# One language-model layer: front and attention of one sequence in each body, and the first expert unit's Gelus behind the exponential of the keys

### Which function is being tuned?

```python
def reference(x, byte_emb, ngram_emb, ngram_gates, W_enc, b_enc, Wq, Wk, Wv, Wo, Wr, W1, b1, W2, b2):
    # x: (8, 256) bytes; embedding: a row of the byte table beside six hashed n-gram rows
    byte_embeds = byte_emb[x]
    for i, n in enumerate((3, 4, 5, 6, 7, 8)):
        idx = _ngram_hash(x, n, 25000)
        acc[:, :s - n + 1] += ngram_emb[i][idx] / n * sigmoid(ngram_gates[i])
    h = concatenate([byte_embeds, acc / 6]) @ W_enc.T + b_enc          # (8, 256, 128)
    # causal linear attention, 8 heads, a second-order feature map of 16 features
    z = _layernorm(h)
    q, k, v = taylor(z @ Wq.T), taylor(z @ Wk.T), z @ Wv.T
    kv_cum, k_cum = cumsum(k * v), cumsum(k)
    h = h + ((q . kv_cum) / (q . k_cum + 1e-12)) @ Wo.T
    # experts choose tokens: each of 8 takes its 1024 best of 2048
    z = _layernorm(h)
    probs = softmax(z @ Wr, axis=0)
    vals, idx = top_k(probs.T, 1024)
    out_e = gelu(z[idx] @ W1 + b1) @ W2 + b2
    return h + zeros.at[idx].add(vals * out_e)
```

### Which lines change?

Each body now holds the front and the attention of sequence n and the tail of n-1; only the first half of the row sums of n+1 is done early. TensorE begins a body with the transposes of the attention of n-1. Loops are unrolled, and the gathers take their offsets from the index tile itself. The spreading products are gone: the keys are copied twice with a mask by even and odd heads, and the scores are fp32 products over 32 rows, two heads at a time; one Square serves two heads. The row sums of a sequence wait for its gathers in three groups. At the end of the front, no Gelu and no rounding copy of unit 0 stands ahead of the exponential of the keys on ScalarE; TensorE's key work comes ahead of the third hidden product, and VectorE begins the search ahead of unit 0's low parts. Below is the core of the diff; of removed runs of more than three lines, which stand in the kernel above, only the first line is shown.

```diff
+ROW_GROUPS = ((0, 0, NG), (1, 0, 4), (1, 4, NG))
...
-        def steps(eng, front_only, body, tail_only):
...
+        def steps(body, tail_only):
+            for n in range(BATCH):
+                body(n)
             tail_only()
...
-            def gather(n, par):
...
+            def gather(n, group):
+                a, first, end = ROW_GROUPS[group]
+                for k in range(first, end):
+                    nc.gpsimd.indirect_dma_start(
+                        rows[:, n % 2, a * NG + k, :], None, table,
+                        bass.IndirectOffsetOnAxis(ap=index[:, n * HALVES + a, k:k + 1], axis=0))\
+                        .then_inc(rows_landed[n % 2][group], 16)
             for group, ((first, end), _) in enumerate(HASH_GROUPS):
                 pool.wait_ge(s["index_ready"], group + 1)
-                for a in range(HALVES):
-                    for k in range(first, end):
+                for row_group, (a, low, high) in enumerate(ROW_GROUPS):
+                    for k in range(max(first, low), min(end, high)):
                         nc.gpsimd.indirect_dma_start(
                             rows[:, 0, a * NG + k, :], None, table,
                             bass.IndirectOffsetOnAxis(ap=index[:, a, k:k + 1], axis=0))\
-                            .then_inc(rows_landed[0][a], 16)
...
+                            .then_inc(rows_landed[0][row_group], 16)
+            for n in range(1, BATCH):
+                if n >= 2:
+                    pool.wait_ge(s["sums_mm"], n - 1)
+                for group in range(len(ROW_GROUPS)):
+                    gather(n, group)
...
             def square(n, g):
-                if used(n * 2):
...
+                if n:
+                    act.wait_ge(s["o_mm"], 2 * (n - 1) + g // 2 + 1)
+                act.wait_ge(s["s_mm"], 4 * n + g + 1)
+                nc.scalar.activation(probs[:, g, :, :], psum[:, score_bank(g):score_bank(g) + 2, 0:3 * P],
+                                     ACT.Square, bias=1.0, scale=0.25).then_inc(s["sq_ready"], 1)
...
-            def qk_high(n):
+            def qk_copies(n):
                 act.wait_ge(s["qk_mm"], n + 1)
-                if used(n):
...
+                if n >= 2:
+                    act.wait_ge(s["s_mm"], 4 * (n - 1))
+                nc.scalar.activation(qk[:, n % 2, 0, :], ps_qk[:, 0, :], ACT.Copy).then_inc(s["qk_ready"], 1)
+                for odd in range(2):
+                    nc.scalar.activation(qk[:, n % 2, 1 + odd, :], ps_qk[:, 1, :], ACT.Identity,
+                                         scale=head_mask[:, odd:odd + 1]).then_inc(s["qk_ready"], 1)
...
-            def front_only():
...
+            def body(n):
+                if n:
+                    yt_copy(n - 1)
+                copy_sums(n)
+                root(n, 0, "stats_ready", "std_ready")
+                if n == 0:
+                    act.wait_ge(s["diags"], 1)
+                else:
+                    root(n - 1, 1, "stats2_ready", "std2_ready")
+                xt_copy(n)
+                qk_copies(n)
                 square(n, 0)
-                spread_copy(n, 2)
-                if front:
-                    root(n + 1, 0, "stats_ready", "std_ready")
                 square(n, 1)
-                spread_copy(n, 3)
...
+                if n:
+                    x2_copies(n - 1)
                 square(n, 2)
-                if front:
-                    xt_copy(n + 1)
                 square(n, 3)
-                if front:
...
+                if n:
+                    log_copy(n - 1)
                 o_copy(n)
-                if front:
...
                 act.wait_ge(s["in_ffn"], 48)
-                gelu(0, 0)
-                log_copy(BATCH - 2)
                 yt_copy(BATCH - 1)
-                gelu(0, 1)
-                high_hidden(0, 0)
                 root(BATCH - 1, 1, "stats2_ready", "std2_ready")
                 nc.scalar.activation(gate_e[:], gate_e[:], ACT.Exp)
-                high_hidden(0, 1)
                 x2_copies(BATCH - 1)
                 log_copy(BATCH - 1)
             for e in range(2):
                 high_weights(e)
-            steps(act, front_only, body, tail_only)
+            steps(body, tail_only)
             act.wait_ge(s["turned_mm"], 1)
             act.wait_ge(s["neg_m_ready"], 1)
             nc.scalar.activation(key[:], ps_turned, ACT.Exp, bias=neg_m[:], accum_out=esum[:])\
                 .then_inc(s["exp_ready"], 1)
-            gelu(0, 2)
...
+            for f in range(FT):
+                gelu(0, f)
+                high_hidden(0, f)
...
-            def qk_low(n):
...
-            def front_only():
...
+            def body(n):
+                tail = Chain("tail_chain", 4 * (n - 1))
+                front = Chain("front_chain", 3 * n)
+                if n:
                     divide(n - 1)
-                if front:
-                    front_norm(n + 1)
+                else:
+                    onehots(0)
+                front_moments(n, front)
+                if n:
+                    tail_moments(n - 1, tail)
+                front_normalise(n, front)
+                if n:
+                    tail_normalise(n - 1, tail)
+                values(n)
                 weigh(n, 0)
                 weigh(n, 1)
-                if sums:
-                    onehots(n + 2)
+                if n:
+                    low_part(n - 1)
                 weigh(n, 2)
-                if tail:
-                    tail_norm(n - 1)
                 weigh(n, 3)
-                if front:
...
+                if n + 1 < BATCH:
+                    onehots(n + 1)
+                if n:
                     maximum(n - 1)
...
+            dve.wait_ge(s["exp_ready"], 1)
             count_candidates(0)
+            for f in range(FT):
+                low_hidden(0, f)
+            dve.wait_ge(s["total_mm"], 1)
+            V.reciprocal(rsum[:], ps_total).then_inc(s["rsum_ready"], 1)
             for u in range(1, HELD_UNITS):
                 step = 2 * (u - FIRST_SEARCH)
...
-            def sum_rows(n, u, par, a):
...
+            def sum_rows(n, group):
+                if n and group == 0:
+                    pe.wait_ge(s["v_ready"], n)
+                a, first, end = ROW_GROUPS[group]
+                pe.wait_ge(rows_landed[n % 2][group], 16 * (end - first) * (n // 2 + 1))
+                for k in range(first, end):
+                    ins = mm(ps_sums[:, half(a)], rows[:, n % 2, a * NG + k, :], gate_diag[:, a, k, :],
                              start=k == 0, stop=k == NG - 1)
-                ins.then_inc(sums_mm[a], 1)
+                if group == len(ROW_GROUPS) - 1:
+                    ins.then_inc(s["sums_mm"], 1)
...
-            def spread(n, g):
...
             def scores(n, g):
-                pe.wait_ge(s["spread_ready"], 4 * n + g + 1)
...
+                pe.wait_ge(s["qk_ready"], 3 * n + 2 + g % 2)
+                if 4 * n + g >= 2:
+                    pe.wait_ge(s["sq_ready"], 4 * n + g - 1)
+                for first in (True, False):
+                    for j in range(2):
+                        r = head_of(g, j) // 2
+                        row = slice(32 * r, 32 * r + 32)
+                        q, k = qk[row, n % 2, 0, :], qk[row, n % 2, 1 + g % 2, :]
+                        bank = psum[:, score_bank(g) + j, :]
+                        if first:
+                            mm(bank.rearrange("p (x q) -> p x q", q=P)[:, 0:3:2, :], k[:, half(0)], q,
+                               start=True, stop=True)
+                        else:
+                            ins = mm(bank[:, P:2 * P], k[:, half(1)], q[:, half(1)], start=True, stop=True)
+                ins.then_inc(s["s_mm"], 1)
...
-            def front_only():
...
+            def body(n):
+                if n == 0:
+                    sum_rows(0, 0)
+                else:
+                    transpose_o(n - 1)
+                sum_rows(n, 1)
+                if n:
+                    transpose_y(n - 1)
+                sum_rows(n, 2)
+                if n:
+                    output_project(n - 1)
+                else:
+                    pe.wait_ge(s["table_ready"], 1)
+                encode(n)
+                transpose_x(n)
+                if n == 0:
+                    pe.wait_ge(s["in_wqkv"], 48)
+                project(n)
+                if n:
+                    transpose_x2(n - 1)
                 scores(n, 0)
-                if tail:
...
                 scores(n, 1)
-                spread(n, 3)
...
+                if n:
+                    router(n - 1)
                 scores(n, 2)
-                if front:
...
+                if n + 1 < BATCH:
+                    sum_rows(n + 1, 0)
+                else:
+                    hidden(0, 0)
                 scores(n, 3)
-                if front:
-                    project(n + 1)
+                if n == 0:
+                    pe.wait_ge(s["in_wo"], 16)
```

(262 more changed lines are left out.)

139 lines of the change are left out of this document (26 added, 113 removed).

### Where does the old version spend its time?

One profiled execution on the slowest core, in us unless ns is written; L12 is line 12 of the kernel. 1 busy time (PEld: TensorE's weight loads), 2 busy tenths in 40 slices (PEclk: granted clock), 3 DMA queues, 4 the chain that ended last, 5 costly groups with the idle time before them and its releaser, 6 DMA issues.

```text
span 372.6 us, 5498 instructions
## 1 busy us (share of the span) xinstructions
PE 316.3 (85%) x1805; PEld 247.3 (66%) x1805; DVE 250.0 (67%) x654; ACT 235.4 (63%) x346; POOL 125.9 (34%) x152
## 2 busy tenths in 40 slices
PE   1076688997997959776799999999999999999994
PEld 0065576685776746554467777777877877777874
DVE  6913245573857695774268897886456699898893
ACT  1211435563654726559388988979988787877750
POOL 5777777777777791000000310402002030120000
PEclk9996989998999978999889999999999999999999
DMA  5511212121111221000000010100751333300003
GB/s 123 167 49 50 52 49 52 49 52 49 49 49 43 53 82 59 1 2 0 0 0 2 1 58 1 56 1 2 269 246 56 113 113 114 113 0 2 0 1 114
DMA packets 13690, 21.34 MB, mean 57 GB/s; under 512 B 2849, under 2 KB 10018, under 8 KB 12578
## 3 DMA queue, kind: packets, MB, share of 16 engines
q1 hardware_dynamic: 10594, 14.74, 11.9%
q0 software_dynamic: 3072, 6.30, 6.5%
HBM read 19.92 MB, written 1.11 MB: 56 GB/s over the span
## 4 chain that ended last, share of the span: by engine, by line
PE 40%; POOL 21%; issue 15%; DVE 15%; ACT 7%; DMA 1%; POOLq 0%; DVEq 0%; ACTq 0%
POOL arena L424 17%; PE psum L1190 11%; PE psum L1192 10%; PE psum L1191 10%; DVE hid_lo L878 4%; POOL arena L434 3%; ACT hid L609 3%; DVE hits L917 2%; ACT hid_hi L617 2%; DVE arena L798 1%; DVE acc L976 1%; PE psum L1115 1%; PE psum L1147 1%; DVE part L966 1%; PE psum L1069 1%
## 5 line engine op out<-in xcount | busy, mean ns | idle before, releaser
L878 DVE TENSOR_TENSOR hid_lo<-hid,hid_hi 128x1024 fp32r<-128x1024 f32 x64 | 81.2, 1272 | 30.5 <-ACT hid_hi L617 30.1
L424 POOL DMA_INDIRECT arena<-in_table,index_b x84 | 81.6, 971 | 29.1 <-issue 23.5
L609 ACT ACTIVATE hid<-psum,b 128x1024 f32<-128x1024 f32 x64 | 71.2, 1114 | 24.0 <-PE psum L1192 23.7
L617 ACT ACTIVATE hid_hi<-hid 128x1024 fp32r<-128x1024 f32 x64 | 67.7, 1059 | 1.7
L449 POOL TENSOR_TENSOR w_lo<-w_in,w_hi 128x512 fp32r<-128x512 f32 x8 | 12.4, 1550 | 165.9 <-ACT w_hi L555 165.8
L1190 PE MATMUL psum<-hid_hi,w_hi 128*128 128x512 f32 x128 | 52.1, 407 | 3.0 <-DVE hid_lo L878 1.8
L1190 PE MATMUL psum<-x_hi,w_hi 128*128 128x512 f32 x128 | 51.4, 402 | 3.1 <-ACT hid L609 3.1
L1069 PE MATMUL psum<-arena 128*128 128x128 f32 x192 | 30.8, 321 | 23.5 <-DMA arena<-in_table,index_b 12.9
L1192 PE MATMUL psum<-x_lo,w_hi 128*128 128x512 f32 x128 | 50.6, 395 | 0.0
L1191 PE MATMUL psum<-x_hi,w_lo 128*128 128x512 f32 x128 | 50.5, 395 | 0.0
L1192 PE MATMUL psum<-hid_lo,w_hi 128*128 128x512 f32 x128 | 50.2, 392 | 0.0
(11 more groups left out here) (171 smaller groups left out, 513.4 us busy)
## 6 DMA issues: line engine op xcount, KB each, us to landing
w_bc<-weights_scratch SPq DMA_DIRECT2D x8, 1024.0 KB, 4.8
w_in<-in_w SPq DMA_DIRECT2D x16, 256.0 KB, 3.1
arena<-in_table,index_b POOLq DMA_INDIRECT x84, 2.6
out<-w_bc SPq DMA_DIRECT2D x4, 256.0 KB, 2.3
w_bc<-in_x_flat SPq DMA_DIRECT2D x1, 512.0 KB, 5.7
arena<-in_table,index POOLq DMA_INDIRECT x12, 3.0
win_i<-in_windows SPq DMA_DIRECT2D x1, 64.0 KB, 1.8
encb<-in_enc_byte_t SPq DMA_DIRECT2D x1, 64.0 KB
```

What stands on the lines that cost most here:

```text
L424: nc.gpsimd.indirect_dma_start(rows[:, par, c, :], None, table, bass.IndirectOffsetOnAxis(ap=index_b[:, par, c:c + 1], axis=0))\
L609: nc.scalar.activation(hid[:, g % HID_SLOTS, :], ps_hid[g % 2], ACT.Gelu, bias=b1[:, u // PARTS, f:f + 1]).then_inc(s["hid_ready"], 1)
L617: nc.scalar.activation(hid_hi[:, f, :], hid[:, g % HID_SLOTS, :], ACT.Copy)\
L878: V.tensor_tensor(hid_lo[:, f, :], hid[:, g % HID_SLOTS, :], hid_hi[:, f, :].bitcast(F32), ALU.subtract).then_inc(s["low_ready"], 1)
```

### How fast was the old version?

| | |
|---|---|
| median of 3 runs | 376.04 us (373.09 to 376.47) |
| profiled execution, span of its records | 374.34 us, 372.6 us |
| TensorE / VectorE / ScalarE / GpSimd busy | 85% / 67% / 63% / 34% of the span |
| mean granted TensorE clock | 0.962 |
| chain that ended last, by engine | PE 40%, POOL 21%, issue 15%, DVE 15%, ACT 7% |
| GpSimd gathers on that chain (L424, L434) | 17% + 3% |
| Gelu / rounding copy of the expert stage (L609, L617) | 1114 ns / 1059 ns each, 64 of each |

### Did it help?

Change in run time: +17.5%.

| | before | after |
|---|---|---|
| median of 4 runs | 375.6 us (373.09 to 376.47) | 441.11 us (438.1 to 443.55) |
| span of the records | 372.6 us | 437.2 us |
| mean granted TensorE clock | 0.962 | 0.871 |
| PE / DVE / ACT / POOL busy | 85 / 67 / 63 / 34% | 78 / 55 / 50 / 28% |

The ratio is 1.1753 (95% interval 1.1643 to 1.1863): the change made the kernel 65.5 us slower.

What follows compares the result with a forecast made beforehand. The prediction took the serial chain within each body, then TensorE's expert products, to bound the kernel: 376 us before, plus 27 for the later exponential, plus 4 for moved Gelus, gives 407. It predicted 406 us, range 388 to 422.

Steps and rivals of the forecast that it cites:

- That the gathers stop being the limit and the chain inside a body takes over: Front: GpSimd's gathers, 12 x 1.25 = 15 us a sequence, no longer set the pace; the chain within a body does.
- A body of 22 us: Front: one sequence's serial chain, from encoding through scores and attention to the next encoding, estimated at 22 us.
- attention to the next encoding: Body: copy, transposes, division and projection between one attention and the next encoding, put at 4 us.
- encoding to the copy of the queries, with the tail's statistics: Body: encoding to projected queries, 7.6 us alone, plus about 1.7 for the tail's residual statistics in VectorE's order.
- copy of the queries to the end of the attention: Body: scores to attention, 12.0 us before, put at 9 without spreading but with router and next sums ahead.
- The first body ending near 43 us: Start of the front: the first sequence's body should end near 43 us; seven more bodies of 22 us follow.
- The exponential some 14 us after the eighth body: End of the front: exponential of the keys some 14 us after the eighth body, against 17.6 before with Gelus between.
- The forecast of 211 us for the exponential: End of the front: eighth body ends near 197 us, exponential of the keys near 211, 27 us later than before.
- Gelus moved behind the exponential, 4 us: Expert unit 0: two Gelus and two rounding copies, 1.1 us each, moved behind the exponential, add about 4 us there.
- Scores as part of the chain inside a body: Body: the scores lie on the chain that sets its length, within the 9 us from scores to attention.
- The other side, gathers still binding and 358 us: Front: bodies overlap enough that gathers still bind; exponential near 163, kernel about 358 us; chance of faster 0.07.

### Why was the prediction right in direction and 35 us short?

The main cause of the 65.5 us is the lost overlap: with one sequence a body, every engine waits in turn for the others, and TensorE, waiting, loses its clock as well. The kernel before with only the new scores put in, its bodies still overlapped, took 381.4 us, 59.7 us less than the changed kernel's 441.1. With TensorE's waits filled, so that its granted clock stayed at 1.00, the changed kernel took 407.4.

- **That the gathers stop being the limit and the chain inside a body takes over: right.** GpSimd, which held 20% of the chain that ended last, holds 2% after the change and waits 12.5 us for a buffer ahead of each of the last three sequences.
- **A body of 22 us: mis-sized, measured 27.2.** The step that failed is the way from the copy of the queries through scores to attention, put at 9 us; it took 15.6. The sum, from the end of one attention to the end of the next, beside one measured body of each kernel (us):

| step | forecast | changed kernel | changed kernel with TensorE's waits filled |
|---|---|---|---|
| attention to the next encoding | 4 | 3.8 | 3.8 |
| encoding to the copy of the queries, with the tail's statistics | 7.6 + 1.7 | 7.9 | 6.7 |
| copy of the queries to the end of the attention | 9 | 15.6 | 11.5 |
| body | 22 | 27.3 | 22.0 |
| granted clock of the last step | | 0.71 | 1.00 |

The 9 us were scaled from the 12.0 us between the last two attentions of the kernel before, at a granted clock of 1.00 (150 to 175 us), and the forecast did not ask what TensorE would do in the new waits. With products of no use in four waits of a body, the kernel took 33.7 us less than the changed kernel: of the 5.2 us a body, 4.1 came back in this step. In it TensorE does the router, two groups of scores and twelve row sums of the next sequence in a row, which took 3.9 us instead of 7.0 (the row sums 1.60 instead of 2.93). Even at the full clock the step is 2.5 us longer than forecast. The encoding step was forecast too long, and its row held the lower clock already: the query product of the first sequence in the kernel before took 1.19 us, against 1.22 after the change and 0.70 with the waits filled.

```profile
31.98 1.19 PE L1096 MATMUL psum<-xn_t,wq 128*128 128x256 f32 x2 [0.56 <-ACT xn_t L513]
```

So it is luck that the body with filled waits took just the 22 us of the forecast: one step was put 2.6 us too high and another 2.5 too low.
- **The first body ending near 43 us: it was earlier.** Its last attention product ran from 39.0 to 39.9 us after the change. That took 3 to 4 us off the miss.
- **The exponential some 14 us after the eighth body: held.** Counted as the 17.6 us before were, from the start of the last attention product, it took 13.7 us (228.7 to 242.4). The forecast of 211 us for the exponential missed because of the bodies. With the waits filled it came at 211.4, and that nearness is luck too: the first body ended earlier than forecast, and the bodies took 22.7 us on average.
- **Gelus moved behind the exponential, 4 us: a little too low.** From the exponential to the end of the span it took 194.8 us after the change and 188.6 before, 6.2 us more. Put alone into the kernel before, this order brought the exponential 3.8 us forward, took 5.6 us more behind it, and cost 2.8 us by the medians.
- **Scores as part of the chain inside a body: right.** With the queries and keys held as fp32r the changed kernel took 417.7 us, 23.4 less. In overlapped bodies the fp32 scores cost 6.9 us over the spreading that they replaced, which is another comparison.
- **The other side, gathers still binding and 358 us: did not happen.** Even with overlapped bodies and the new scores, where the gathers held 23% of the chain, the time was 381.4 us.

In round numbers, of the 65.5 us some 7 belong to the scores and some 3 to the Gelus, as each alone cost over the kernel before. The remaining 56 are what is left, and stand for the bodies of one sequence; they also hold the unrolled loops and the gathers' new offsets, which no run took apart, though the trace has a gather every 1.25 us as before and none on the chain behind the first sequence. Some 34 of the 65.5 came back when TensorE's clock was kept up. These parts come from different kernels and need not add exactly: the products on the path and the clock at which they run multiply.

The Trainium skill, "TensorE: Matmul & The Clock Gate", section "What's actually happening", gives the two levels of the clock, 1.2 and 2.4 GHz, and says that the default is the throttled one. The runs here agree: 1.22 and 0.70 us for the query product, first with its wait and then with the wait filled. Had the forecast asked at which level TensorE would work on the way to the attention, it could have taken the 1.19 us of the query product, in the trace that its rows come from, as a price behind a wait.

### What carries over to other kernels?

A chain summed from a busy stage holds only while TensorE stays busy: when a change makes it wait for VectorE and ScalarE in turn, price its products behind each wait at the lower clock too. Here that was 5 of 27 us a body, and a row that was taken behind a wait, as the query product of the first body, held it already. When overlap is taken away, every step that was hidden comes onto the path, so price it anew there: here the form of the scores was worth 23.4 us in serial bodies (fp32 against fp32r), and changing it cost 6.9 us in overlapped ones (fp32 against the spreading). A sum that comes out right can hide steps that are wrong both ways, so compare it step by step.

### What did the hardware show?

Work for TensorE that nobody reads made the kernel faster by 33.7 us, because the products of use behind it ran at the full clock (0.70 instead of 1.22 us for the query product).

GpSimd's splitting of weights, four subtractions of 1.25 us each behind its last gather, runs at the same time as one VectorE instruction that takes far longer than elsewhere. The timeline of VectorE in the kernel with the filled waits (the same form took 0.28 us elsewhere):

```profile
147.55 5.17 DVE L728 TENSOR_SCALAR arena<-arena 128x256 f32<-128x256 f32 x1
```

The four subtractions ran from 147.65 to 152.57 us, and the VectorE instruction ended at 152.72. The Trainium skill, "SBUF — State Buffer", section "SBUF: two separate sides", describes a port pair of VectorE and GpSimd that one of them holds for a whole instruction while the other blocks; the 5.17 us agree with blocking over all four, though no run here shows the port itself. In the kernel before, with its four subtractions from 133.45 to 138.38 us, the same happened to a normalisation, and there it stood on the chain that ended last:

```profile
133.33 5.40 DVE L767 TENSOR_SCALAR xn<-h,mv,rstd 128x128 f32<-128x128 f32 x2
```

Such a long VectorE instruction is in all these kernels. In the changed kernel it is one of 2.64 us instead of 0.69, and it took one body of the kernel with filled waits from 22.0 to 25.4 us. What it adds to or takes from the 65.5 us was not separated.
